# A gated cross-attention and feed-forward block on one core: the engines' loop over eight pairs, written out in a row

### What does this kernel compute?

```python
# x (64, 64, 256) f32, ctx (64, 64, 256) f32, 32 heads of 8, hidden 1024; L0_* are the weights
def attention(x, context, Wq, Wk, Wv):
    q, k_raw, v_raw = x @ Wq.T, context @ Wk.T, context @ Wv.T
    q = q.reshape(b, n, 32, 8).transpose(0, 2, 1, 3)
    kv = jnp.concatenate([k_raw, v_raw], axis=-1).reshape(b, m, 32, 8, 2)
    k, v = kv[..., 0].transpose(0, 2, 1, 3), kv[..., 1].transpose(0, 2, 1, 3)
    q, k = _rmsnorm(q), _rmsnorm(k)
    attn = jax.nn.softmax(jnp.einsum('bhnd,bhmd->bhnm', q, k) * 8 ** -0.5, axis=-1)
    out = jnp.einsum('bhnm,bhmd->bhnd', attn, v)
    return out.transpose(0, 2, 1, 3).reshape(b, n, 256)

def ffn(x, w_gate, w_up, w_down):
    return (jax.nn.silu(x @ w_gate.T) * (x @ w_up.T)) @ w_down.T

x = x + jnp.tanh(g_xattn[0]) * attention(_layernorm(x), ctx, Wq, Wk, Wv)
x = x + jnp.tanh(g_ffn[0]) * ffn(_layernorm(x), w_gate, w_up, w_down)
```

### What does the change do?

All 40 slots of TensorE, ScalarE, VectorE and GpSimd are written out one after the other. Each slot knows its group and its place as constants, so each wait compares with a constant. The flag `looped` goes, and what depended on it is decided by the group's number: a few waits that the written-out slots repeated (on the split weights, and on `norm_done`) are now made only in the slots that first need them. The work of each slot and its order within each engine stay as they are.

```diff
--- before.py
+++ after.py
@@ -50,19 +50,19 @@
 
 
 
-    def __init__(self, turn, half, q, looped):
-        self.turn, self.half, self.q, self.looped = turn, half, q, looped
+    def __init__(self, turn, half, q):
+        self.turn, self.half, self.q = turn, half, q
         self.grp = turn * 2 + half
 
     def back(self, n):
 
         place = GROUP * self.half + self.q - n
         turns, place = divmod(place, 2 * GROUP)
-        return Step(self.turn + turns if turns else self.turn, place // GROUP, place % GROUP, self.looped)
+        return Step(self.turn + turns, place // GROUP, place % GROUP)
 
     def exists(self):
 
-        return self.looped or 0 <= GROUP * self.grp + self.q < PAIRS
+        return 0 <= GROUP * self.grp + self.q < PAIRS
 
     def done(self, back=0, per=1):
 
@@ -86,21 +86,16 @@
         out = []
         for piece in FFN_PIECES[self.q]:
             back = 2 if piece[0] == "D" else 1
-            ok = self.looped or 0 <= self.grp - back < GROUPS
+            ok = 0 <= self.grp - back < GROUPS
             out.append(piece if ok else None)
         return out
 
 
-def slots(eng, emit):
-
-    two_groups = [(half, q) for half in range(2) for q in range(GROUP)]
-    for half, q in two_groups:
-        emit(Step(0, half, q, False))
-    with eng.Fori(1, GROUPS // 2) as turn:
-        for half, q in two_groups:
-            emit(Step(turn, half, q, True))
-    for half, q in two_groups[:GROUP + 4]:
-        emit(Step(GROUPS // 2, half, q, False))
+def slots(emit):
+
+    for i in range(PAIRS + 2 * GROUP):
+        group, q = divmod(i, GROUP)
+        emit(Step(group // 2, group % 2, q))
 
 
 def run(work, pair, *more):
@@ -109,22 +104,22 @@
         work(pair, *more)
 
 
-FIRST = Step(0, 0, 0, False)
+FIRST = Step(0, 0, 0)
 
 
 def is_first(s):
-    return not s.looped and (s.grp, s.q) == (0, 0)
+    return (s.grp, s.q) == (0, 0)
 
 
 FILL_PAIRS = 6
 
 
 def filling(s):
-    return not s.looped and 0 <= GROUP * s.grp + s.q < FILL_PAIRS
+    return 0 <= GROUP * s.grp + s.q < FILL_PAIRS
 
 
 def feeding(s):
-    return s.looped or GROUP * s.grp + s.q >= GROUP + 3
+    return GROUP * s.grp + s.q >= GROUP + 3
 
 
 def wait(eng, sem, value):
@@ -248,7 +243,7 @@
 
         def split_in_slot(s):
 
-            if s.looped or s.grp > 0 or not 1 <= s.q <= 3:
+            if s.grp > 0 or not 1 <= s.q <= 3:
                 return []
             return [QKV_PIECES + 2 * s.q - 2, QKV_PIECES + 2 * s.q - 1]
 
@@ -295,18 +290,18 @@
                     load_weights(2 * s.q)
                     load_weights(2 * s.q + 1)
 
-            load_pair(Step(0, 0, 0, False))
+            load_pair(Step(0, 0, 0))
             load_weights(0)
             load_weights(1)
             for q in range(1, GROUP):
-                load_pair(Step(0, 0, q, False))
+                load_pair(Step(0, 0, q))
             for col, g in enumerate((g_attn, g_ffn)):
                 sp.dma_start(gates[:, col:col + 1], g.partition_broadcast(P)).then_inc(S["gate_in"], 16)
             load_weights(2)
             load_weights(3)
             for i in range(PAIRS + 2):
                 group, q = divmod(i, GROUP)
-                emit(Step(group // 2, group % 2, q, False))
+                emit(Step(group // 2, group % 2, q))
 
 
         @block.tensor
@@ -335,7 +330,7 @@
 
             def project(s, part):
 
-                if not s.looped:
+                if is_first(s):
                     pe.wait_ge(S["w_lo"], QKV_PIECES)
                 pe.wait_ge(S["tT_hi_done"], s.done())
                 pe.wait_ge(S["tT_lo_done"], s.done())
@@ -414,7 +409,7 @@
                     _, j, part = piece
                     if (j, part) == (0, 0):
                         pe.wait_ge(S["gt_done"], s.group_count(CH, 1))
-                        if not s.looped:
+                        if s.grp == 2:
                             pe.wait_ge(S["w_lo"], len(pieces))
                     if j >= 3 and part == 0:
                         pe.wait_ge(S["out_ready"], s.group_count(GROUP, 2, j - 2))
@@ -432,12 +427,12 @@
                 if c == 0 and not up:
                     pe.wait_ge(S["yT_hi_done"], s.group_count(GROUP, 0))
                     pe.wait_ge(S["yT_lo_done"], s.group_count(GROUP, 0))
-                    if not s.looped:
+                    if s.grp == 1:
                         pe.wait_ge(S["w_lo"], UP_PIECES)
                         pe.wait_ge(S["norm_done"], FILL_PAIRS)
                 n = 2 * c + up
                 if n < 3:
-                    wait(pe, S["out_ready"], s.group_count(GROUP, 2, n + 2) if s.looped or s.grp > 1 else 0)
+                    wait(pe, S["out_ready"], s.group_count(GROUP, 2, n + 2) if s.grp > 1 else 0)
                 elif up:
                     pe.wait_ge(S["gt_done"], s.group_count(CH, 1, c))
                 else:
@@ -468,7 +463,7 @@
                 ffn_piece(s.back(2), 4)
                 ffn_piece(s.back(2), 5)
 
-            slots(pe, emit)
+            slots(emit)
 
 
         @block.scalar
@@ -542,9 +537,9 @@
 
             def store_out(s):
 
-                if s.looped or s.grp >= 2:
+                if s.grp >= 2:
                     if s.q == 1:
-                        last = not s.looped and s.grp - 2 == GROUPS - 1
+                        last = s.grp - 2 == GROUPS - 1
                         for j in range(GROUP) if last else (None,):
                             rows = slice(0, GROUP) if j is None else slice(j, j + 1)
                             act.wait_ge(S["out_ready"], s.group_count(GROUP, 2, rows.stop))
@@ -584,7 +579,7 @@
             squash_gates()
             act.wait_ge(S["zeroed"], 2)
             act.wait_ge(S["kz_zeroed"], 1)
-            slots(act, emit)
+            slots(emit)
             act.wait_ge(S["out_stored"], 16 * (GROUPS - 1 + GROUP))
 
 
@@ -771,7 +766,7 @@
                 split_weights(i)
             run(t_lo, FIRST)
             zero_and_halve_gate()
-            slots(dve, emit)
+            slots(emit)
 
 
         @block.gpsimd
@@ -841,7 +836,7 @@
                 h_rest(s.back(2), 3)
                 h_rest(s.back(2), 5)
 
-            slots(pool, emit)
+            slots(emit)
 
 
 # ---- launch: one core; weights are only transposed and their rows put in order ----
```

### Where does the old version spend its time?

How to read it: one execution, slowest core, us unless ns; L and a number is a source line. 1 busy time by engine, 2 the same in 40 slices (tenths; PEclk the granted TensorE clock), 3 DMA queues, 4 the chain that set the end, 5 groups by cost and what they waited for, 6 DMA issues and landing times.

```text
span 514.8 us, 14538 instructions
## 1 busy us (share of the span) xinstructions
PE 471.9 (92%) x5504; PEld 403.5 (78%) x5504; DVE 345.6 (67%) x783; ACT 265.9 (52%) x586; POOL 302.7 (59%) x649
## 2 busy tenths in 40 slices
PE   4476669999999999899999999899999999999997
PEld 3354557888988897788988898688988898869887
DVE  5657666788568867488578866588578866654441
ACT  3456455666456535566366545466366545642340
POOL 1555755687567765487567765577567765642340
PEclk9967787999999999899999999899999999999999
DMA  7267454446474436235464335245464334340101
GB/s 224 46 157 168 94 92 84 83 76 81 74 124 83 83 68 111 54 64 81 84 124 83 71 72 117 43 74 83 84 124 82 65 72 95 55 49 1 41 1 41
DMA packets 117131, 42.58 MB, mean 83 GB/s; under 512 B 102992, under 2 KB 116304, under 8 KB 117072
## 3 DMA queue, kind: packets, MB, share of 16 engines
q1 hardware_dynamic: 112800, 37.50, 39.5%
q10 hardware_dynamic: 4272, 4.20, 2.6%
HBM read 12.32 MB, written 4.19 MB: 32 GB/s over the span
## 4 chain that ended last, share of the span: by engine, by line
PE 83%; DVE 5%; issue 4%; POOL 3%; ACT 3%; DMA 2%; SPq 1%; POOLq 0%; ACTq 0%; DVEq 0%
PE bank L319 23%; PE bank L320 21%; PE bank L321 21%; PE bank L387 7%; PE bank L372 4%; PE bank L397 2%; PE bank L405 2%; PE bank L329 1%; PE bank L332 1%; DVE wup_lo L599 1%; DMA kT<-kz 1%; POOL nt L804 1%; POOL rqk L811 1%; POOL nt L806 1%; ACT p L487 1%
## 5 line engine op out<-in xcount | busy, mean ns | idle before, releaser
L826 POOL TENSOR_TENSOR h_lo<-hb,h_hi 128x512 fp32r<-128x512 f32 x64 | 82.6, 1293 | 52.9 <-ACT h_hi L541 52.7
L319 PE MATMUL bank<-yT_hi,wup_hi 128*128 128x512 f32 x256 | 105.2, 411 | 0.0
L320 PE MATMUL bank<-yT_lo,wup_hi 128*128 128x512 f32 x256 | 101.3, 396 | 0.0
L321 PE MATMUL bank<-yT_hi,wup_lo 128*128 128x512 f32 x256 | 101.2, 395 | 0.0
L817 POOL TENSOR_TENSOR kz<-qk,kz 128x256 f16<-128x256 f32 x64 | 48.9, 782 | 51.4 <-ACT kz L520 51.4
L319 PE MATMUL bank<-wdn_hi,h_hi 128*128 128x256 f32 x256 | 74.3, 290 | 0.1
L487 ACT ACTIVATE p<-bank 128x512 f32<-128x512 f32 x128 | 69.0, 594 | 8.0 <-PE bank L372 7.9
L321 PE MATMUL bank<-wdn_hi,h_lo 128*128 128x256 f32 x256 | 72.1, 282 | 0.0
L320 PE MATMUL bank<-wdn_lo,h_hi 128*128 128x256 f32 x256 | 71.9, 281 | 0.0
L319 PE MATMUL bank<-wqkv_hi,tT_hi 128*128 128x256 f32 x192 | 62.5, 326 | 8.3 <-issue 4.6
L541 ACT ACTIVATE h_hi<-hb 128x512 fp32r<-128x512 f32 x64 | 40.2, 628 | 53.2 <-DVE hb L720 53.2
(11 more groups left out here) (69 smaller groups left out, 963.3 us busy)
## 6 DMA issues: line engine op xcount, KB each, us to landing
xbuf<-x SPq DMA_DIRECT2D x32, 128.0 KB, 2.1
cbuf<-ctx_in SPq DMA_DIRECT2D x32, 128.0 KB, 2.2
out<-obuf ACTq DMA_DIRECT2D x7, 512.0 KB, 3.2
stage<-w_up SPq DMA_DIRECT2D x4, 512.0 KB, 4.8
kT<-kz SPq DMA_TRANSPOSE x64, 4.5
stage<-w_down SPq DMA_DIRECT2D x2, 512.0 KB, 5.3
stage<-w_qkv SPq DMA_DIRECT2D x2, 384.0 KB, 3.3
qT<-q SPq DMA_TRANSPOSE x32, 3.3
```

The lines of the kernel that those rows point to most:

```text
L319: mm(o, lh, rh, start=first, stop=False)
L320: mm(o, lh, rl, start=False, stop=False)
L321: return mm(o, ll, rh, start=False, stop=last)
L826: g.tensor_tensor(h_lo[:, c, :], hb[:, c % 3, :], h_hi[:, c, :].bitcast(F32), ALU.subtract).then_inc(S["h_lo_done"], 1)
```

### How fast was the old version?

| | us |
|---|---|
| median of 3 runs | 517.38 (517.34 to 517.93) |
| profiled execution | 517.03, span 514.8 |
| TensorE matmul busy | 471.9 (92%) |
| VectorE busy | 345.6 (67%) |
| GpSimd busy | 302.7 (59%) |
| ScalarE busy | 265.9 (52%) |
| chain that ended last, share of TensorE | 83% |
| chain that ended last, share of "issue" | 4% |

### What did the forecast say?

The prediction took TensorE to bound the kernel where the change acts; only its two jumps back counted, 2 x 4.12 = 8.2 us, with nothing added for fetching straight code: 517.4 - 8.2 = 509.2 us, range 507.0 to 512.0 us.

### What happened to the run time?

New time over old: 0.9844, so faster.

The kernel after the change takes 509.69 us in the median (509.48 to 510.6) against 517.38 us (517.34 to 517.93) before. The medians differ by 7.7 us, a quotient of 0.9851; the ratio with its 95% interval is 0.9844 (0.982 to 0.9869). The profiled execution took 509.56 us, with a span of 507.7 us.

A forecast was written before the change was run, and what follows sets the result against it.

The forecast's parts named there:

- The loop's two jumps back: Where a turn ends and the body restarts, at 205.29 and 321.90 us: 2 x 4.12 = 8.2 us saved by writing out.
- the gap: TensorE's "issue" gap of 2.35 and 2.27 us at turn ends, taken for jump back and refetch of first instructions.
- The lower clock behind the gap: After the gap, granted clock 0.78 in 205 to 212 us; projections and attention run partly at 1.2 GHz, within 4.12 us.
- the 4.12 us of each jump: Output transposes 18.12 us apart across a turn's end against 14.00 inside a turn; gap and lower clock together.
- the prediction's sum of 8.2: Both jumps back, 2 x 4.12 us, taken off 517.4 us; nothing else counted.
- Straight code is fetched in time: Written-out stream, fetched anew in every slot: no gap, as in the loop's first turn; 0 us added.
- The way to the other side: Four engines' code fetched late in each of 24 slots, about 0.5 us each: 12 us cost, 521 us; slower 0.05.
- that the loop of the other engines is worth nothing: Removed register arithmetic and repeated waits overlap TensorE's work: worth nothing.

### Why was the prediction right?

The prediction was 509.2 us, from 507.0 to 512.0, and faster; measured were 509.69 us against 517.38.

**The main cause.** The loop's two jumps back each made TensorE, which bounds the middle of the kernel, stop for code that had to be fetched again. Before, slots 15 and 23, the last slots before a jump, each took some 4.1 us more (18.12 and 18.05 us instead of 14.0 between output transposes); written out they take 14.02 and 14.04 us. That is 8.1 us, and TensorE is busy 126.00 of the 126.00 us that hold both places. With TensorE's stream alone written out the kernel kept most of the gain (ratio 0.9862 to the kernel before), and with one of the two jumps left exactly one 18.13 us distance was left (ratio 0.9901).

**The jump and the code behind it.** The prediction took the gap for the jump back and the refetch of the body's first instructions. The near jump bears that out: the kernel after the change with two jumps back over two instructions put into TensorE's stream, in the same two places, had no gap, 14.03 us across both, and a ratio of 0.9839 to the kernel before. In the fairest comparison, with the other three engines written out as well and TensorE jumping back over its eight slots, the gaps were 1.86 and 1.79 us. So the price hangs on how far back the jump goes, not on the jump.

The fetches stand in the traces. The instruction queue q8, whose count changes with TensorE's stream alone, carried 48 packets of 16,384 bytes with two jumps over eight slots, whether the other engines were looped or not, 46 with one such jump, and 44 with TensorE written out or with the two near jumps: two more for each far jump. In the DMA records, one of these packets starts shortly before each of the seven gaps seen (four in two profiles of the kernel before, two with the other three engines written out, one with one jump left) and takes 0.93 to 0.96 us; from its start to the first matmul behind the gap it is 2.73 to 2.79 us in all seven. What TensorE does in the 1.8 us between the packet's end and that matmul is not recorded. The Trainium skill, "Runtime: NRT & Kernel Launch", section "Instruction fetch mechanics", says that instructions are prefetched in sequence only, and that a taken branch to a target outside the two pages at hand waits for a transfer; the far and the near jump here agree with it.

The gap is half a microsecond shorter with the other three engines written out (1.86 and 1.79 us against 2.25 to 2.37 us), but the fetch is not quicker: it takes the same 2.7 to 2.8 us. It starts 0.93 and 0.95 us before TensorE falls idle instead of 0.37 to 0.48 us, so more work is still ahead of it. Nor do four engines fetch at the same moment: the other queue with instructions, q14, follows the other engines (11 packets with them looped, 19 with them written out), and it has no packet between 190 and 430 us in either profile of the kernel before. Why TensorE's fetch starts earlier with the others written out stays open.

**The lower clock behind the gap.** The prediction counted it into the 4.12 us of each jump. It is there, but not every time. In a second profile of the unchanged kernel before, the clock stayed at 1.00 behind a gap of 2.37 us, and that distance was 16.66 us; at the other jump of the same run, with a gap of 2.25 us and the clock at 0.57 in the stretch behind it, the distance was 18.04 us. So about 2.3 us of a jump's 4.1 are the gap, 1.4 to 1.5 (18.04 - 16.66 + 0.12 for the longer gap) the half clock, and some 0.3 (16.66 - 14.02 - 2.37) neither of the two. The clock fell at five of the seven jumps seen. That the prediction's sum of 8.2 met the 8.1 of the first profile is therefore in part luck: the two jumps of the second profile cost 2.6 and 4.0 us.

**Straight code is fetched in time.** The prediction read from the loop's first turn, fresh code with no gap, that 24 slots of fresh code would have none. Shown: no distance over 14.12 us from slot 8 to slot 31 in either profile after the change, while 44 instruction packets of 0.9 to 1.6 us each landed over the span. The way to the other side, a late fetch in every slot, did not come.

**The step that missed: that the loop of the other engines is worth nothing.** The prediction said that the removed register arithmetic and repeated waits hide behind TensorE. With TensorE looped and only the other three written out the ratio was 0.9959 (0.9929 to 0.9989), some 2 us. Two parts of it are in the traces. The two gaps shrank by half a microsecond each; in the full change this is no gain of its own, as the gaps go altogether. And in the last slot but one of a turn TensorE's transposes waited for VectorE's normalised input. The waits of the kernel before from 97 to 437 us (engine, line, waited for: us in total, times, longest):

```profile
PEld bank L329 <- DVE xn L616: 0.6, 3, 0.2
```

That wait is not there in the same stretch after the change, nor with TensorE looped and the others written out. From the output transposes of slots 14, 22 and 30 to the next slot's it took 14.25, 14.32 and 14.26 us before and 14.12 after, which is the 0.46 us that slots 8 to 31 gained beyond the two jumps. With TensorE alone written out and the others looped these distances stayed at 14.31 to 14.32 us. So of what the prediction put at nothing, the full change shows some 0.5 us. The loop of which of the three engines makes VectorE's input late was not tried.

**Why 7.7 us.** Slots 8 to 31 got 8.57 us shorter in the profiled pair, and 0.57 us came at the end, but the fill, slots 0 to 7, was 2.04 us longer: 7.10 us between the two spans, 7.7 between the medians. The longer fill is not shown to be the change's doing. A second profile of the kernel before reached slot 8 at 99.47 us instead of 97.30, and a second one of the kernel after at 101.00 instead of 99.34; the other four kernels profiled reached it at 99.13 to 100.64, so 97.30 is the one that stands apart. In the fill TensorE waits and the clock falls and rises, not at the same places each time: the clock row begins 9967787 and 9968787 in the two profiles of the kernel before, 9659688 and 9867778 in those of the kernel after. Of the 0.57 us at the end a part is scatter, too: that stretch took 86.00 and 85.76 us before, 85.43 and 85.57 after. In another series, the same kernel before took 515.4 to 520.7 us. That the forecast came within 0.5 us of the median is finer than this scatter, and so in part luck.

### What carries over to other kernels?

Look at the last matmul of a loop's body and the first behind the jump: an idle stretch put down to "issue" there, often with a fall of the clock behind it, was here the price of the jump on the engine that bounds the kernel. It was 2.3 us of gap and, in most cases, 1.5 us of half clock, in a body of 117 us (213.84 to 330.38 us); it was paid in TensorE's own stream, so writing out that stream alone brought most of the gain. The count of packets on the page's instruction queue tells whether code was fetched again: 48 with the two jumps, 44 without. Before writing out a loop, see whether its first turn, or other code that runs once, has gaps at the pace of the body; here it had none, and the longer code had none either.

### What did the runs show of the hardware?

- A jump back over two instructions in TensorE's stream cost nothing that can be seen (14.03 us across it, as without it); a jump over a body of eight slots stopped it for 1.79 to 2.37 us.
- Each jump over eight slots added two packets of 16,384 bytes to the instruction queue (48, 46 and 44 packets with two, one and no such jump). From the start of the first one to the first matmul behind the gap it was 2.73 to 2.79 us in seven of seven; the gap is what TensorE's work still at hand does not cover of it, 0.37 to 0.48 us of work in five cases and 0.93 and 0.95 us in two.
- Straight code for 24 slots, fetched in packets of 0.9 to 1.6 us, left no gap: TensorE was busy 126.00 of the 126.00 us from slot 15 to slot 24, and no slot took over 14.12 us.
- After gaps of 1.79 and 2.37 us the granted clock stayed at 1.00 (2.4 GHz), and after gaps of 1.86, 2.25, 2.27, 2.33 and 2.35 us it fell for a while to the lower level (1.2 GHz), to a mean of 0.57 to 0.78 in stretches of 3.5 to 7 us there: the gap's length alone does not tell which. A fall cost about 1.5 us here.
